# First pair's first queries made in the preparation of an attention kernel, first batch's values spread later

## The edit

The first pair's queries of the first 512 tokens are made in the preparation. Each head of the pair has one projection (QM), and one projection (QT) gives the rotated rows of both heads already swapped, from a copy of the rotation weights with its halves exchanged (wqt, by TH and TL). ScalarE's copy and the four swap DMAs of these queries are gone; VectorE multiplies out of PSUM (U1, U2), GpSimd adds (UA) and makes ql (UL), ScalarE makes qh (UH). Body r = -1 is gone, and the first half's scores of the first pair wait for no semaphore of the queries. The first batch's values are spread, and the first two pairs' wqs stored, behind both swaps of body 0 instead of ahead of the first and behind each. The mask is loaded and cleared in the preparation. The preparation's four orders are new. The diff, cut:

```diff
+        u_rot1, u_rot2 = sb("u_rot1", [P, 2, QC]), sb("u_rot2", [64, 2, QC])
+        wqt = sb("wq_turned", [P, 2, 2, ROPE], F32R)
...
+        def QM(a):
+            return ("proj_ps", 0, 0, "m", a)
+
+        def QT():
+            return ("proj_ps", 0, 0, "t")
...
-        TENSOR = [TX(2, 1, 0), TX(2, 0, 0), TX(2, 0, 1), TX(2, 1, 1), PJ(2, 0, "q"), PJ(2, 0, "k"),
...
-                  PR(13), PJ(1, 1, "q"), PJ(1, 1, "k"), PR(14), PR(15), TV(1)]
-        VECTOR = [ST(2, 0), INL(), ST(2, 1), ST(3, 0), XL(2, 1, 0), XL(2, 0, 0), ST(3, 1), XL(2, 0, 1),
...
-        SCALAR = [INH(), NM(2, 0), XH(2, 1, 0), XH(2, 0, 0), NM(2, 1), NM(3, 0), XH(2, 0, 1), XH(2, 1, 1),
...
-        POOL = [RS(2, 0), RS(2, 1), RS(3, 0), RS(3, 1), KA(2, 0), KL(2, 0), KA(2, 1), KL(2, 1), RS(0, 1),
...
+        TENSOR = [TX(2, 0, 0), TX(2, 0, 1), TX(2, 1, 1), TX(2, 1, 0), PJ(2, 1, "q"), PJ(2, 1, "k"), TX(3, 0, 0), PJ(2,
+                  0, "q"), TX(3, 1, 0), PJ(2, 0, "k"), TX(3, 1, 1), TX(3, 0, 1), PJ(3, 0, "q"), TV(2), PJ(3, 1, "q"),
+                  PJ(3, 1, "k"), PJ(3, 0, "k"), PR(0), PR(2), TX(0, 0, 0), TX(0, 1, 0), PR(12), PR(4), PJ(0, 0, "k"),
+                  PR(11), PR(6), TX(0, 1, 1), TX(0, 0, 1), PR(7), PJ(0, 0, "q"), PJ(0, 1, "q"), PR(13), PR(3), TV(3),
+                  TX(1, 1, 0), PR(1), PJ(0, 1, "k"), TX(1, 0, 0), PR(5), QM(0), QT(), TX(1, 0, 1), QM(1), TX(1, 1, 1),
+                  PJ(1, 0, "q"), PR(8), PR(9), TV(0), PJ(1, 0, "k"), PJ(1, 1, "q"), PJ(1, 1, "k"), PR(10), PR(14),
+                  PR(15), TV(1)]
+        VECTOR = [ST(2, 0), ST(2, 1), ST(3, 0), XL(2, 0, 0), ST(3, 1), INL(), XL(2, 0, 1), XL(2, 1, 1), XL(2, 1, 0),
+                  QL(2, 1), R2(2, 1), XL(3, 0, 0), XL(3, 1, 0), R1(2, 0), R1(2, 1), R2(2, 0), XL(3, 1, 1), QL(2, 0),
+                  XL(3, 0, 1), R2(3, 0), QL(3, 0), ST(0, 0), RL(), R1(3, 0), R2(3, 1), QL(3, 1), ST(0, 1), PL(0),
+                  XL(0, 0, 0), XL(0, 1, 0), PL(12), PL(2), PL(4), R1(3, 1), TL(), ST(1, 0), XL(0, 0, 1), XL(0, 1, 1),
+                  PL(6), PL(11), ST(1, 1), PL(7), R1(0, 0), PL(13), R2(0, 0), QL(0, 0), QL(0, 1), R2(0, 1), XL(1, 1,
+                  0), R1(0, 1), XL(1, 0, 0), U1(0), U2(0), PL(3), PL(1), XL(1, 0, 1), U2(1), U1(1), XL(1, 1, 1), R2(1,
+                  0), QL(1, 0), R1(1, 0), PL(5), PL(9), PL(8), R1(1, 1), R2(1, 1), PL(10), PL(14), QL(1, 1), PL(15)]
+        SCALAR = [INH(), NM(2, 0), XH(2, 0, 0), NM(2, 1), XH(2, 0, 1), XH(2, 1, 1), NM(3, 0), XH(2, 1, 0), QH_(2, 1),
+                  NM(3, 1), XH(3, 0, 0), XH(3, 1, 0), XH(3, 0, 1), XH(3, 1, 1), QH_(2, 0), QH_(3, 0), KH(2, 0), KH(2,
+                  1), RH(), VO(2), TH(), QH_(3, 1), NM(0, 0), PH(0), PH(2), KH(3, 0), XH(0, 0, 0), XH(0, 1, 0),
+                  PH(12), PH(4), NM(0, 1), XH(0, 1, 1), XH(0, 0, 1), PH(11), PH(6), PH(7), QH_(0, 0), NM(1, 0), QH_(0,
+                  1), PH(13), VO(3), XH(1, 1, 0), KH(3, 1), NM(1, 1), XH(1, 0, 0), PH(1), XH(1, 0, 1), PH(3), KH(0,
+                  0), KH(0, 1), XH(1, 1, 1), PH(8), PH(5), UH(0), QH_(1, 0), VO(0), PH(9), UH(1), QH_(1, 1), PH(10),
+                  PH(14), KH(1, 0), PH(15), KH(1, 1), VO(1)]
+        POOL = [RS(2, 0), RS(2, 1), RS(3, 0), RS(3, 1), KA(2, 0), KA(2, 1), KL(2, 0), RS(0, 0), KA(3, 0), RS(0, 1),
+                KL(2, 1), KL(3, 0), RS(1, 0), KA(3, 1), RS(1, 1), KL(3, 1), KA(0, 0), KA(0, 1), UA(0), KL(0, 0), KL(0,
+                1), UA(1), UL(0), KA(1, 0), UL(1), KA(1, 1), KL(1, 0), KL(1, 1)]
         COUNT = {}
         for order in (TENSOR, VECTOR, SCALAR, POOL):
             for x in order:
...
-                            "proj_ps": lambda: [R1(*y[1:3])] if y[3] == "k" else [QL(*y[1:3]), R2(*y[1:3])],
+                            "proj_ps": lambda: {"k": [R1(*y[1:3])], "q": [QL(*y[1:3]), R2(*y[1:3])],
+                                                "m": [U1(y[-1])], "t": [U2(0), U2(1)]}[y[3]],
...
+        def turned(part, h):
+            return wqt[:, part, :, 32 * h:32 * h + 32]
+
+        def half_rope(h):
+            return raw_pe[:, 0, :, 32 * h:32 * h + 32]
+
+        def early_low(eng, x):
+            a = x[1]
+            eng.wait_ge(*done(UH(a)))
+            for k in range(KC):
+                for g in range(2):
+                    eng.wait_ge(*done(TX(1, k, g)))
+            return eng.tensor_tensor(t.ql[:, a, 0:QC], u_rot1[:, a, :], t.qh[:, a, 0:QC].bitcast(F32), ALU.subtract)
 
         WQ_PARTS = [(t.wqs, slice(0, 2)), (wq, slice(2, PAIRS))]
 
...
+            sp.dma_start(t.mask[:, N - P:N], ins["mask"]).then_inc(t.mask_loaded, 16)
...
+            def queries(x):
+                pe.wait_ge(*done(QL(0, 0)))
+                if x == QT():
+                    pe.wait_ge(*done(TL()))
+                    weights = [wqt[:, wp].rearrange("p a r -> p (a r)") for wp in range(2)]
+                else:
+                    a = x[4]
+                    pe.wait_ge(*done(RL()))
+                    pe.wait_ge(*done(PL(HEADS.index(a))))
+                    weights = [t.wqs[:, 0, wp, a * P:(a + 1) * P] for wp in range(2)]
+                for wp in range(2):
+                    last = mm(nc, ps[:, bank(x), :], weights[wp], t.xq[:, 0, 0:QC], wp == 0, wp == 1)
+                return last
+
             def project(x):
+                if len(x) > 4 or x == QT():
+                    return queries(x)
                 _, b, c, w = x
...
+            def turned_high(x):
+                act.wait_ge(rope_loaded, 16)
+                for h in range(2):
+                    last = nc.scalar.mul(turned(0, h), half_rope(1 - h), SCALE)
+                return last
+
+            def early_high(x):
+                a = x[1]
+                act.wait_ge(*done(UA(a)))
+                for k in range(KC):
+                    for g in range(2):
+                        act.wait_ge(*done(TX(0, k, g)))
+                return nc.scalar.copy(t.qh[:, a, 0:QC], u_rot1[:, a, :])
...
+            def turned_low(x):
+                dve.wait_ge(*done(TH()))
+                for h in range(2):
+                    last = nc.vector.scalar_tensor_tensor(out=turned(1, h), in0=half_rope(1 - h), scalar=float(SCALE),
+                                                          in1=turned(0, h).bitcast(F32), op0=ALU.mult, op1=ALU.subtract)
+                return last
+
+            def early_rotated(x):
+                a = x[1]
+                dve.wait_ge(tables_loaded, 32)
+                dve.wait_ge(*done(QM(a)))
+                return nc.vector.tensor_tensor(u_rot1[:, a, :], ps[:, bank(QM(a)), :], t.cosT[:, 0:QC], ALU.mult)
+
+            def early_turned(x):
+                a = x[1]
+                dve.wait_ge(tables_loaded, 32)
+                dve.wait_ge(*done(QT()))
+                return nc.vector.tensor_tensor(u_rot2[:, a, :], ps[64 * a:64 * a + 64, bank(QT()), :], t.sinT[:, 0:QC],
+                                               ALU.mult)
...
+            def early_sum(x):
+                a = x[1]
+                pool.wait_ge(*done(U1(a)))
+                pool.wait_ge(*done(U2(a)))
+                return nc.gpsimd.tensor_tensor(u_rot1[0:64, a, :], u_rot1[0:64, a, :], u_rot2[:, a, :], ALU.add)
...
+            nc.gpsimd.memset(t.mask[:, 0:N - P], 0.0).then_inc(t.mask_cleared, 1)
...
-        FIRST_ROPE = [ROT(0, 0), ROT(0, 1), LOW(0, 0), LOW(0, 1)]
...
         def exists(x, r):
+            if x[0] in ("q", "raw", "sw", "rot", "high", "low") and x[1] == 0 and r < 0:
+                return False
             return 0 <= r + age(x) < B * PAIRS
 
-        BODIES = range(-1, LAST + 1)
+        BODIES = range(LAST + 1)
 
...
         def vector_body(r):
-            return FIRST_ROPE if r < 0 else body(VECTOR, VECTOR_FIRST, VECTOR_LAST, r)
+            return body(VECTOR, VECTOR_FIRST, VECTOR_LAST, r)
...
                 if r == 0:
-                    if n in (0, 1):
-                        sp.dma_start(t.wq_dram[n], t.wqs[:, n].bitcast(F32)).then_inc(wq_kept[n], 16)
+                    if n == 1:
+                        sp.wait_ge(t.values_stored, 32)
+                        for a in range(4):
+                            load_values(0, a)
+                        for k in range(2):
+                            sp.dma_start(t.wq_dram[k], t.wqs[:, k].bitcast(F32)).then_inc(wq_kept[k], 16)
                     if n >= 2:
                         load_acc(0, n - 2)
...
-            sp.dma_start(mask[:, N - P:N], ins["mask"]).then_inc(mask_loaded, 16)
             for r in BODIES:
-                if r == 0:
-                    sp.wait_ge(t.values_stored, 32)
-                    for a in range(4):
-                        load_values(0, a)
                 if 1 <= r and r + 1 < LAST:
...
-                    pe.wait_ge(q_split, at_pair(LOW(c, a), r))
+                    if c > 0 or r > 0:
+                        pe.wait_ge(q_split, at_pair(LOW(c, a), r))
...
-            nc.gpsimd.memset(mask[:, 0:N - P], 0.0).then_inc(mask_cleared, 1)
```

(45 more changed lines are left out.)

## The program it belongs to

```python
q = x @ Wqa @ Wqb                       # x: (4, 1024, 256), rank 64, 16 heads of 128 + 64
q_nope, q_pe = (q[..., :NOPE], q[..., NOPE:])
ckv = x @ Wkva
compressed, k_pe = (ckv[..., :KV_RANK], ckv[..., KV_RANK:])
kv = compressed @ Wkvb                  # k_nope and v of each head
q_pe = _rope(q_pe)
k_pe = _rope(k_pe)
scores = jnp.einsum('bhnd,bhmd->bhnm', qf, kf) * scale   # causal mask, softmax
attn = jax.nn.softmax(scores, axis=-1)
out = jnp.einsum('bhnm,bhmd->bhnd', attn, v)
return out.transpose(0, 2, 1, 3).reshape(b, n, HEADS * VDIM) @ Wout
```

## Baseline

| | us |
|---|---|
| median of 3 runs | 1635.77 |
| lowest, highest | 1633.21, 1638.87 |
| the profiled execution | 1635.59 |
| its span in the profile | 1633.5 |
| TensorE (PE) busy | 1533.4 (94%) |
| VectorE (DVE) busy | 1160.9 (71%) |
| ScalarE (ACT) busy | 801.9 (49%) |
| GpSimd (POOL) busy | 928.2 (57%) |

### Its profile

The page is one execution under the profiler, slowest core; times in us unless marked ns, Lnnn a source line. Parts: engine busy times, 40 slices in busy tenths (PEclk is TensorE's granted clock), DMA queues, the critical chain, the costliest instruction groups (busy, mean ns, idle before and its releaser), DMA issues. The chain is left out here.

```text
span 1633.5 us, 68004 instructions
## 1 busy us (share of the span) xinstructions
PE 1533.4 (94%) x29424; PEld 1279.1 (78%) x29424; DVE 1160.9 (71%) x2609; ACT 801.9 (49%) x1725; POOL 928.2 (57%) x783
## 2 busy tenths in 40 slices
PE   5679999999999999999999899997899999999998
PEld 4568777877777878777887778886688888888887
DVE  6768887888778888887888778888554455445442
ACT  6645555555555555555555455554343333333332
POOL 4366676767676766676767676765343442342322
PEclk9889999999999999999999999999799999999999
DMA  8422211122222112322122212112521222122020
GB/s 302 129 76 65 71 48 43 46 58 61 75 69 75 42 49 62 88 55 68 53 59 63 68 55 56 36 36 87 147 65 44 87 72 78 46 71 87 25 84 13
DMA packets 98936, 114.98 MB, mean 70 GB/s; under 512 B 37520, under 2 KB 61840, under 8 KB 98640
## 3 DMA queue, kind: packets, MB, share of 16 engines
q1 hardware_dynamic: 98640, 110.65, 23.5%
HBM read 78.74 MB, written 15.07 MB: 57 GB/s over the span
## 5 line engine op out<-in xcount | busy, mean ns | idle before, releaser
L1468 ACT ACTIVATE probs<-aps,nmax 128x896 f32<-128x896 f32 (+7 forms) x512 | 378.1, 740 | 411.9 <-DVE nmax L1516 400.1
L1516 DVE CUSTOM_DVE_ANT_0 aps<-aps,mask_row 128x896 f32<-128x896 f32 (+7 forms) x512 | 380.8, 759 | 123.2 <-PE aps L47 119.5
L1194 POOL TENSOR_TENSOR rot<-rot,sinT 64x512 f32<-64x512 f32 x126 | 160.4, 1273 | 294.2 <-DMA rot<-rot 294.2
L47 PE MATMUL aps<-kTh,qh 128*128 128x512 f32 (+3 forms) x768 | 290.4, 378 | 16.1 <-DVE ql L1203 7.2
L47 PE MATMUL aps<-pT_second,vrep 32*64 32x128 f32 (+1 forms) x15616 | 265.2, 261 | 24.8 <-issue 21.6
L1939 POOL TENSOR_TENSOR sg<-sg,mass_b 128x512 f32<-128x512 f32 x88 | 114.8, 1304 | 291.1 <-ACT sg L1837 290.8
L47 PEld LDWEIGHTS aps<-pT_second,vrep 32*64 32x64 f32 x15616 | 225.7, 131 | 65.1 <-issue 52.4
L1526 DVE STREAM_TRANSPOSE pT_second<-probs 128x896 f32<-128x896 f32 (+3 forms) x256 | 264.0, 1032 | 5.5 <-ACT probs L1468 5.3
L47 PE MATMUL aps<-kTl,qh 128*128 128x512 f32 (+3 forms) x768 | 259.2, 345 | 0.5 <-issue 0.3
L1885 DVE TENSOR_TENSOR act_sb<-fps,sg 128x512 f32<-128x512 f32 x88 | 60.6, 689 | 230.3 <-PE fps L47 179.6
L47 PE MATMUL aps<-kTh,ql 128*128 128x512 f32 (+3 forms) x768 | 222.6, 344 | 0.0
(11 more groups left out here) (198 smaller groups left out, 2903.8 us busy)
## 6 DMA issues: line engine op xcount, KB each, us to landing
rot<-rot SPq DMA_DIRECT2D x256, 64.0 KB
linv_b<-inverses_scratch SPq DMA_DIRECT2D x128, 128.0 KB, 3.0
mass_b<-mass_scratch SPq DMA_DIRECT2D x64, 256.0 KB, 3.9
wqs<-wq_scratch SPq DMA_DIRECT2D x30, 256.0 KB, 3.5
mass_b<-mass_scratch SPq DMA_DIRECT2D x48, 96.0 KB, 4.0
raw_numbers<-in_x SPq DMA_DIRECT2D x8, 512.0 KB, 6.6
vrep<-values_scratch SPq DMA_DIRECT2D x16, 256.0 KB, 4.4
inverses_scratch<-linv_t SPq DMA_DIRECT2D x256, 1.0 KB
```

The lines of the kernel that those rows point to most:

```text
L47: return nc.tensor.matmul(out, lhsT, rhs, start=start, stop=stop, skip_group_check=True)
L1194: eng.tensor_tensor(rot2[:, k, :], rot2[:, k, :], t.sinT[:, cols], ALU.mult).then_inc(q_turned, 1)
L1468: nc.scalar.activation(probs[:, SLOT[x, r], 0:w], sps[:, at:at + w], ACT.Exp, bias=nmax[:, c, a, j:j + 1], scale=-1.0, accum_out=lsum[:, c ...
L1516: nc.vector.tensor_tensor_reduce(out=s, in0=s, in1=mask[:, N - PW[c][j]:N], scale=-1.0, scalar=3.0e38, op0=ALU.add, op1=ALU.min, accum_out ...
```

## Timing with the edit

The kernel needs nearly the same time, 0.49% less.

The changed kernel takes 1630.6 us (median of 8 runs, 1624.2 to 1633.65); the kernel before takes 1636.29 us beside it (median of 8, 1633.21 to 1643.11). The ratio is 0.9951, 95% interval 0.9937 to 0.9966: faster by 0.34 to 0.63%. The ratio alone stands for 8.0 us, the difference of the medians is 5.7 us, and the two profiled executions differ by 4.7 us of span.

The account below looks back on a forecast made before the run. Where the change acts, nothing was taken as bound by throughput: TensorE idles 7.23 us for ql. Terms -8.7 (earlier scores) - 1 (clock) + 3 (longer preparation) = -6.7 us of 1635.8 gave 1629.1 us, range 1624.5 to 1634.5.

Parts of the forecast that it names:

- The scores were to begin about 8.7 us sooner: Start of the attention: body 0 goes straight to scores after one query's two matmuls, 9.39 - 0.72 = about 8.7 us sooner.
- The second half's queries were to start as much sooner: Body 0: their copy no longer waits for the first half's, their swap precedes the values' DMAs; the gain should last.
- The clock was to stay up: After the hand-over: without the pause, TensorE's 5.91 us busy at clock 0.64 may shrink some 2 us, 1 counted.
- Given back: Preparation: VectorE gains 2.8 us of products, TensorE about 2.2 us; 3 us counted for all, new orders 2 us either way.
- GpSimd's four new operations in its idle time: Preparation: four GpSimd operations at 1.26 us fit in its idle time unless its tail grows.
- The sum: Whole kernel: -8.7 for earlier scores, -1 for the clock, +3 for longer preparation, -6.7 us of 1635.8.

## Looking back

### Why the prediction was right

The forecast was 1629.1 us, in a range of 1624.5 to 1634.5, and 64% for faster by over 0.3%. The measured 1630.6 us and a ratio of 0.9951 (0.9937 to 0.9966) lie inside. The main cause of the measured outcome is the one it named: the first pair's first scores no longer wait for a copy, two pairs of swap DMAs, rotation and split. They begin 0.54 us behind the hand-over (the start of TensorE's first matmul of the attention), not 9.39 us, and as the hand-over itself is 2.17 us later, 6.68 us sooner in all. For this to last, the first of the second half's swaps at least has to go ahead of the first batch's values. The parts show that both are needed and the new orders are not: with the early queries and the values put back ahead of the swaps the kernel took 0.9996 of before, with the values between the two swaps 0.9964, with the values' move alone 0.9999, with the new orders of the preparation alone 1.0024, and with early queries and late values in the old orders 0.9965. The change also took away body r = -1 and moved the mask's load and clearing; the start of the attention follows GpSimd's last operation by 0.35 us where it was 0.71 us, and which of these did that was not tested.

Step by step:

- The scores were to begin about 8.7 us sooner after the hand-over. Measured 8.85 us (9.39 - 0.54). Right.
- The second half's queries were to start as much sooner, because their copy no longer waits for the first half's and their swap is ahead of the values' DMAs. Measured: GpSimd's first rotation starts 4.04 us behind the hand-over against 12.93 us, 8.9 us sooner. Of these, 7.9 us are the copy (0.75 us behind the hand-over against 8.65 us) and 1.0 us is the swap (from its first issue to the rotation 2.68 us against 3.67 us). Right, and the place of the values matters more than that 1.0 us shows: with the values put back ahead of the swaps the first scores still began 0.99 us behind the hand-over, but TensorE then idled 8.42 us for the second half's queries, and the ratio was 0.9996. The early queries move the limit to the next chain, and only the later values free that one.
- The clock was to stay up, of which 1 us was counted. This step missed. The gain came at first: the first half's scores took 4.26 us instead of 5.17 us, and at VectorE's reciprocal of that half the changed kernel led the one before by 7.65 us. But over the next stretch, up to the next pair's first reciprocal, the granted clock was 0.87 where it was 0.91 in the kernel before. For the same 710 matmuls TensorE was busy 32.49 us instead of 31.54 us, and the lead was down to 6.57 us: nothing of the 1 us was left. This is one execution of each kernel.
- Given back were to be 3 us of a longer preparation, from VectorE's and TensorE's new work, with GpSimd's four new operations in its idle time. Measured 2.17 us (73.64 against 71.47 us): the sign is right, the size 0.8 us too large. Where it lies fits the account. VectorE's last product for the keys ends at 69.44 us instead of 67.43 us, GpSimd's last key sum starts right behind it, 2.06 us later than before, and from there to the hand-over it is 4.06 us against 3.95 us. GpSimd had waited 0.63 us for that product, so its new operations did fit in. With GpSimd's last 1.26 us moved to VectorE the hand-over came only 0.14 us sooner behind that sum, as SyncE's issues of the last values' stores then ended 1.0 us behind GpSimd. What the jobs cost apart from the orders stays open: with the jobs put into the old orders the hand-over was at 77.72 us, with the new orders and no such jobs at 74.35 us, and striking jobs out also changes the PSUM banks of the others.
- The sum took it that a lead at the end of the first pair reaches the end of the kernel. The ratio, which stands for 8.0 us, and the medians' 5.7 us agree with that on average, and in one execution it need not hold: the lead was 11.0 us at 585 us, 4.0 us at 847 us, and 4.7 us from 1164 us on, where it stays. So a single pair of traces would have put the gain at 4.7 us.

That the sum of 6.7 us lies so near to the lead of 6.57 us is partly luck: the 1 us of the clock that didn't stay and the 0.8 us that the preparation didn't cost nearly cancel.

The Trainium skill, "TensorE: Matmul & The Clock Gate", Part 1, has the clock at one of two levels, 1.2 or 2.4 GHz, set by how busy the array has been recently. The trace agrees in the levels: over 78 to 84 us the granted clock is 0.50 in the kernel before, where TensorE had idled 7.23 us, and 1.00 in the changed one, where it had been at work since the hand-over. It also shows that an idle time taken away doesn't take the low stretches away for good: the clock is 0.72 over 99 to 105 us and again over 111 to 117 us of the changed kernel.

### What to carry to other kernels

When a dependent chain is pulled out of an idle stretch, look at once for the chain behind it: here the second half's swaps shared a queue with the spread of the values, and the early queries showed no gain (ratio 0.9996) until the values went behind the swaps. A small DMA that an engine waits for goes ahead of large ones on its queue, even where moving the large ones by themselves gains nothing (ratio 0.9999). Before work is put into a stage that ends in a hand-over of all engines, find what ends it last, and follow that back: here GpSimd and SyncE's queue end within 0.24 us of each other, and GpSimd's last sum waits for a product of the fullest engine, VectorE.

### What was not expected of the hardware

- A swap of two 32-row pieces that was issued behind four spreads of 256 KB took 1.75 to 1.85 us of the queue's time for its first issue, where otherwise 0.51 to 0.59 us, and 5.63 to 5.98 us from there to the rotation, where it took 2.67 to 2.72 us with no spread ahead. In the kernel before, where the swap was issued 2.0 us after the last spread's issue had ended, it took 3.67 us. So large DMAs slow the issue of a small one, besides its landing.
- One and the same preparation handed over at 71.47 and 70.29 us, another at 73.64, 72.44 and 73.06 us: 1.2 us between executions, with no difference in the preparation's program.
- Over a thousand us of equal instructions the lead of one kernel over another moved between 11.0 and 4.0 us, and behind the attention it stood still at 4.7 us.
